# A two-layer transformer and state-space program: weights of the second layer loaded during attention, weight preparation moved inside each phase

**Profiler page.** One profiled execution on the slowest core, in us unless ns is written; L12 is line 12 of the kernel. 1 busy time (PEld: TensorE's weight loads), 2 busy tenths in 40 slices (PEclk: granted clock), 3 DMA queues, 4 the chain that ended last, 5 costly groups with the idle time before them and its releaser, 6 DMA issues. The chain is left out here.

```text
span 2625.2 us, 39867 instructions
## 1 busy us (share of the span) xinstructions
PE 2217.7 (84%) x13956; PEld 1037.1 (40%) x13956; DVE 1855.0 (71%) x4540; ACT 1458.5 (56%) x2779; POOL 1453.0 (55%) x1312
## 2 busy tenths in 40 slices
PE   2689988988988998998898984689999999998487
PEld 1223323323323332332332322356656666665343
DVE  5777776776777777777677732378778877787487
ACT  2166566566566656656656662465565565654164
POOL 2365665665666566566556540355565655555266
PEclk9799999999999999999999996799999999999699
DMA  3221112112111111211211101000000000000121
GB/s 112 53 47 45 37 37 53 32 32 51 37 37 41 45 37 33 57 25 39 51 37 26 44 5 44 6 13 9 13 13 9 17 9 13 13 5 5 35 58 45
DMA packets 73286, 86.91 MB, mean 33 GB/s; under 512 B 9216, under 2 KB 59520, under 8 KB 72960
## 3 DMA queue, kind: packets, MB, share of 16 engines
q1 hardware_dynamic: 73088, 84.37, 12.8%
HBM read 21.16 MB, written 12.58 MB: 13 GB/s over the span
## 5 line engine op out<-in xcount | busy, mean ns | idle before, releaser
L320 DVE TENSOR_REDUCE mS<-ps 128x1 f32<-128x512 f32 x1024 | 676.9, 681 | 301.8 <-PE ps L655 297.5
L452 ACT ACTIVATE pr<-ps 128x512 f32<-128x512 f32 x1024 | 585.7, 597 | 388.0 <-PE ps L639 368.1
L518 POOL TENSOR_TENSOR prs<-pr 128x512 f32<-128x512 f32 x384 | 488.0, 1291 | 247.5 <-ACT pr L452 247.5
L639 PE MATMUL ps<-qst,kst 97*128 97x512 f16 x1024 | 396.8, 391 | 54.0 <-ACT pr L452 52.8
L655 PE MATMUL ps<-kst,qst 96*128 96x512 f16 x1024 | 400.0, 392 | 37.2 <-DVE mS L320 26.4
L677 PE MATMUL ps<-pr,vt 128*32 128x512 f32 x2048 | 278.7, 617 | 0.0
L639 PEld LDWEIGHTS ps<-qst,kst 97*128 97x128 f16 x1024 | 99.0, 98 | 418.1 <-ACT pr L452 308.1
L522 POOL TENSOR_TENSOR terms<-terms 128x512 f32<-128x512 f32 x128 | 162.9, 1272 | 88.7 <-DVE terms L313 88.7
L313 DVE TENSOR_TENSOR terms<-ps,rope 128x512 f32<-128x512 f32 x256 | 173.2, 678 | 35.0 <-POOL lo L527 29.9
L527 POOL TENSOR_TENSOR lo<-terms,hi 128x512 f16<-128x512 f32 x128 | 148.4, 1159 | 76.9 <-ACT hi L432 76.9
L655 PEld LDWEIGHTS ps<-kst,qst 96*128 96x128 f16 x1024 | 101.0, 99 | 151.3 <-DVE mS L320 81.3
(11 more groups left out here) (264 smaller groups left out, 4558.2 us busy)
## 6 DMA issues: line engine op xcount, KB each, us to landing
qst<-hi SPq DMA_DIRECT2D x128, 128.0 KB, 2.4
kst<-hi SPq DMA_DIRECT2D x128, 128.0 KB, 2.4
qst<-lo SPq DMA_DIRECT2D x64, 128.0 KB, 2.4
kst<-lo SPq DMA_DIRECT2D x64, 128.0 KB, 2.4
x<-in_q SPq DMA_DIRECT2D x16, 256.0 KB, 2.8
rope<-in_rope SPq DMA_DIRECT2D x1, 4096.0 KB, 12.6
x<-yold SPq DMA_DIRECT2D x16, 256.0 KB, 2.5
m_x<-x SPq DMA_DIRECT2D x16, 256.0 KB, 2.8
```

What stands on the lines that cost most here:

```text
L320: v.tensor_reduce(mS[:, b % 2, t, s:s + 1], ps[:, 2 + n % 2, :], AX, ALU.max).then_inc(S["s_read"], 1)
L452: a.activation(pr[:, s % 2, g, :], ps[:, g % 2, :], ACT.Exp, scale=ATT_SCALE).then_inc(S["exp"], 1)
L518: g.tensor_tensor(prs[:, c, :], pr[:, 0, c, :], pr[:, 1, c, :], ALU.add).then_inc(S["prs"], 1)
L639: mm(ps[:, g % 2, :], kst[:, h, P * kt:P * kt + P], qst[:, h, :], start=True, stop=True).then_inc(S["st"], 1)
```

**Timings so far.**

- median of 3 runs: 2628.72 us (2628.07 to 2629.76)
- the profiled execution's own time: 2626.98 us
- its span in the profile: 2625.2 us
- mean granted TensorE clock (1.0 is full): 0.948
- busy share of the span: PE 84%, DVE 71%, ACT 56%, POOL 55%

**Task.**

```python
x = x + 0.5 * _L0_ffn_ref(_layernorm(x), theta, phi, theta_noise, phi_noise)   # sqrt((x cos)^2 + (x sin)^2)
x = x + _L0_attn_ref(_layernorm(x), Wq, Wk, Wv, Wo)                            # 16 heads, rope, softmax
x = x + 0.5 * _L0_ffn_ref(_layernorm(x), theta, phi, theta_noise, phi_noise)
x = x + 0.5 * _L1_ffn_ref(_layernorm(x), gate_w, gate_b, expert_w, expert_b)
x = x + _L1_attn_ref(_layernorm(x), W_in, A_log, dt_bias, B_norm_bias, C_norm_bias, W_out)  # state-space scan
x = x + 0.5 * _L1_ffn_ref(_layernorm(x), gate_w, gate_b, expert_w, expert_b)

def _L1_ffn_ref(x, gate_w, gate_b, expert_w, expert_b):
    gate = jnp.einsum('bsd,ed->bse', x, gate_w) + gate_b
    _, idx = jax.lax.top_k(gate, 2)
    counts = jnp.zeros((8,), dtype=x.dtype).at[idx.reshape(-1)].add(1.0)     # over all tokens of all sequences
    expert_out = jax.nn.relu(jnp.einsum('bsd,ehd->bseh', x, expert_w) + expert_b)
    return jnp.einsum('bseh,e->bsh', expert_out, counts) / idx.size
```

**Patch.** Layer 0's loads and its preparation of weights become part of the attention phase: the first sequence is loaded second, its norm goes ahead of the split of `wq`, `wk`, `wv`, and raw weights wait in tiles of the phase that are not yet in use. Layer 1's weights are loaded into the place of the rope table, by DMAs issued in iteration 17 of the attention phase. The blocks that load layer 1 and that scale the experts are gone; their work stands at the head of the mixer phase and the last phase. In the last phase the sum is turned after expert 7 instead of 5, the negated mean moves from VectorE to GpSimd, and 6 sequences are loaded ahead instead of 8.

```diff
 # attention phase, queue of DMAs
-                sp.dma_start(x8[:, 0:NT, :], q_in[0].rearrange("(t p) d -> p t d", p=P)).then_inc(S["x_in"], 16)
-                sp.dma_start(w["rope"][:], rope_in).then_inc(S["rope_in"], 16)
+                sp.dma_start(ang, ins["angles"]).then_inc(S["angles_in"], 16)
+                sp.dma_start(x8[:, 0:NT, :], ins["q"][0].rearrange("(t p) d -> p t d", p=P)).then_inc(S["x_in"], 16)
+                sp.dma_start(w["ident"][:], ins["ident"]).then_inc(S["ident_in"], 16)
+                for n in given:
+                    sp.dma_start(given[n], ins[n]).then_inc(S["loaded"], 16)
+                sp.dma_start(w["rope"][:], ins["rope"]).then_inc(S["rope_in"], 16)
                 for i in range(ITERATIONS):
+                    if i == BATCH + 1:
+                        sp.wait_ge(S["pair_free"], 4 * NG * BATCH)
+                        for dst, src in later:
+                            sp.dma_start(dst, src).then_inc(S["later"], 16)
...
 # attention phase, VectorE
+                def weights():
+                    dve.wait_ge(S["loaded"], 16 * len(given))
+                    wait(v.tensor_tensor(w["wo"][:, :, :], wo2[:, :, 0, :], wo2[:, :, 1, :], ALU.add))
+                    v.tensor_scalar(w["wo"][:, :, :], w["wo"][:, :, :], 1.0 / W_SCALE, None, ALU.mult)
+                    for name, f in full.items():
...
+                        wait(v.tensor_scalar(f, f, W_SCALE, None, ALU.mult))
+                        wait(v.tensor_copy(h, f))
+                        ins = v.tensor_tensor(l, f, h, ALU.subtract)
+                    ins.then_inc(S["weights"], 1)
...
+                        if i == 0 and q == AT["aggr1"] + 1:
+                            weights()
                         if i == 0 and q in ONES_AT:
...
 # mixer phase, VectorE (TensorE gets the matmul against ones, ScalarE the Exp of a_log, ahead of their loops)
+                dve.wait_ge(S["counted"], 1)
+                wait(v.tensor_reduce(share[:, :], ps[:, 7, 0:NT * TOPK * EXPERTS].rearrange("p (a e) -> p e a", e=EXPERTS),
+                                     AX, ALU.add))
...
+                v.tensor_tensor(ew["w"][:, :, :], w["ew"][:, :, :], share[:, :].rearrange(
+                    "p (e o) -> p e o", o=1).to_broadcast([P, EXPERTS, D]), ALU.mult).then_inc(S["ew"], 1)
+                dve.wait_ge(S["rate"], 1)
+                wait(v.tensor_scalar(w["a"][:], w["a"][:], -1.0, None, ALU.mult))
...
 # last phase
-    AHEAD, OUT = 8, 2
+    AHEAD, OUT = 6, 2
...
-                    v.tensor_scalar(nmean[:, k, :], mv[:, k, :, 0], -1.0, None, ALU.mult)
                     v.tensor_scalar(veps[:, k, :], mv[:, k, :, 1], LN_EPS, None, ALU.add).then_inc(S["var"], 1)
...
+                shares()
                 statistics(0)
+                weights()
                 statistics(1)
...
                     pool.wait_ge(S["var"], all_of("var", b))
+                    g.tensor_scalar(nmean[:, k, :], mv[:, k, :, 0], -1.0, None, ALU.mult)
...
+                pe.wait_ge(S["ew"], 1)
...
-                        if e == 5 and b:
+                        if e == 7 and b:
                             turn_sum(b - 1)
```

More of the change, by code:

```diff
@@ L81, with attention_phase @@
 HEAD_GROUPS = 6
-def attention_phase(nc, q_in, rope_in, x3_out, w, cnt_acc):
+def attention_phase(nc, ins, x3_out, w, cnt_acc, later):
     with ExitStack() as ctx:
@@ L134, in attention_phase @@
                  "pv", "den", "norm", "wo", "x2", "v", "dve", "x_out", "ones",
-                 "xnh", "xnl", "v_ps", "prs", "dn", "dd", "o", "shift", "rope_in")
+                 "xnh", "xnl", "v_ps", "prs", "dn", "dd", "o", "shift", "rope_in", "later",
+                 "angles_in", "ident_in", "loaded", "angles", "sin", "start", "weights")
         S = {n: ctx.enter_context(nc.semaphore("a_" + n)) for n in names}
@@ L142, in attention_phase @@
         assert nums[-1] - nums[0] + 1 == len(nums)
+        first, second = (pr[:, k].rearrange("p t n -> p (t n)") for k in range(2))
+        full = {"wq": first[:, 0:1024], "wk": first[:, 1024:1024 + 2 * KVD], "wv": second[:, 0:KVD]}
+        wo2 = second[:, 512:1536].rearrange("p (g c d) -> p g c d", g=NG, c=2)
+        ang = second[:, 1536:2048].rearrange("p (c d) -> p c d", c=4)
+        red, turns = (xnTo[:, 256 * k:256 * k + 256].rearrange("p (c d) -> p c d", c=2) for k in range(2))
+        given = {"wq": full["wq"].rearrange("p (g c n) -> p g c n", g=NG, c=2),
+                 "wk": full["wk"].rearrange("p (c n) -> p c n", c=2), "wv": full["wv"], "wo": wo2,
+                 **{n: w[n][:] for n in ("gwT", "gate_b", "iota")}}
         AT = ATTENTION_AT
@@ L241, in _ @@
                         sp.wait_ge(S["y_new"], i + 1)
-                        sp.dma_start(x8[:, 0:NT, :], q_in[i + 1].rearrange("(t p) d -> p t d", p=P)).then_inc(S["x_in"], 16)
+                        sp.dma_start(x8[:, 0:NT, :], ins["q"][i + 1].rearrange("(t p) d -> p t d", p=P)).then_inc(S["x_in"], 16)
                     if is_old(i):
@@ L256, in _ @@
                 sp.wait_ge(S["x_out"], 16 * BATCH)
+                sp.wait_ge(S["later"], 16 * len(later))
             @block.vector
@@ L351, in _, with wait @@
                 ONES_AT = (AT["aggr1"] + 1, AT["turn1"], AT["ffn"], AT["squares"], AT["aggr2"] + 1, AT["turn2"])
+                def wait(ins):
+                    dve.wait_ge(S["dve"], mark(ins))
+                def weights():
[3 more added lines that the diff above has]
+                    for name, f in full.items():
+                        flat = {"wq": "p g c n -> p (g c n)", "wk": "p c n -> p (c n)", "wv": "p n -> p n"}[name]
+                        h, l = (w[name][:, c].rearrange(flat) for c in range(2))
+                        wait(v.tensor_scalar(f, f, W_SCALE, None, ALU.mult))
+                        wait(v.tensor_copy(h, f))
+                        ins = v.tensor_tensor(l, f, h, ALU.subtract)
+                    ins.then_inc(S["weights"], 1)
+                v.memset(w["ones"][:, :], 1.0)
+                v.memset(cnt_acc[:, :], 0.0)
+                v.memset(w["minus_half"][:, :], -0.5).then_inc(S["start"], 1)
+                dve.wait_ge(S["angles_in"], 16)
+                wait(v.tensor_tensor(red, ang[:, 0:4:2, :], ang[:, 1:4:2, :], ALU.add))
+                wait(v.tensor_scalar(red[:, 0, :], red[:, 0, :], float(np.pi) / 2, None, ALU.add))
+                reduce_angle(v, wait, red, turns).then_inc(S["angles"], 1)
                 stats_done, div_done = [0], [0]
@@ L453, in exponentials @@
                                  scale=ATT_SCALE).then_inc(S["exp"], 1)
+                act.wait_ge(S["angles"], 1)
+                a.activation(w["csT"][:, :], red.rearrange("p c d -> p (c d)"), ACT.Sin).then_inc(S["sin"], 1)
                 for i in range(ITERATIONS):
@@ L528, in low @@
                                     hi[:, p // NG, p % NG, :], ALU.subtract).then_inc(S["lo"], 1)
+                pool.wait_ge(S["start"], 1)
                 for i in range(ITERATIONS):
@@ L577, in ffn @@
                 def ffn(i, k):
+                    if i == 0 and k == 0:
+                        pe.wait_ge(S["sin"], 1)
                     if k < 2:
@@ L621, in project @@
                         pe.wait_ge(S["xnl"], i + 1)
+                        if i == 0:
+                            pe.wait_ge(S["weights"], 1)
                         if is_old(i):
@@ L697, in denominators_directly @@
                     ins.then_inc(S["dd"], 1)
+                pe.wait_ge(S["ident_in"], 16)
                 for i in range(ITERATIONS):
@@ L778, in layout_p1, with layer0_tiles @@
     }
-def load_layer0(nc, ctx, ins, cnt_acc):
+def layer0_tiles(nc, ctx, rope):
     sb = lambda name, shape, dt=F32: ctx.enter_context(nc.sbuf_tensor(name, shape, dt))
-    w = {"rope": sb("rope", [P, 4, NG, SEQ]), "wq": sb("wq", [P, 2, NG, 2, P], F16),
+    return {"rope": rope, "wq": sb("wq", [P, 2, NG, 2, P], F16),
          "wk": sb("wk", [P, 2, 2, KVD], F16), "wv": sb("wv", [P, 2, KVD], F16), "wo": sb("wo", [P, NG, D]),
@@ L789, in load_layer0 @@
          "gate_b": sb("gate_b", [P, NT, EXPERTS]), "iota": sb("iota", [P, NT, EXPERTS])}
[L790 to L839, removed]
@@ L840, in load_layer0 @@
-    return w
 N_STATE, R, HP, M_HEADS = 64, 2, 8, 32
@@ L934, in expert_weights @@
[L934 to L941, removed]
-            def _(pe):
-                nc.tensor.matmul(pc[:, :], w["moves"][:, 1, :], cnt_acc[:, :], start=True, stop=True).then_inc(counted, 1)
-            @block.vector
-            def _(dve):
-                v, n = nc.vector, [0]
-                def wait(i):
-                    n[0] += 1
-                    i.then_inc(vd, 1)
-                    dve.wait_ge(vd, n[0])
-                dve.wait_ge(counted, 1)
-                wait(v.tensor_reduce(share[:, :], pc[:, :].rearrange("p (a e) -> p e a", e=EXPERTS), AX, ALU.add))
-                wait(v.tensor_scalar(share[:, :], share[:, :], 0.5 * scale / (BATCH * SEQ * TOPK), None, ALU.mult))
```

(87 more changed lines are left out.)

**Outcome.** Change in run time: -1.1%.

The changed kernel took 2600.94 us (median of 4 runs, 2598.96 to 2601.90) against 2629.12 us for the kernel before in the same session: 28.2 us less, a ratio of 0.9892 with a 95% interval of 0.9875 to 0.9909. The profiled execution has a span of 2597.1 us where that of before had 2625.2, 28.1 us less, so its timeline can be split by stretches. Busy time has hardly moved (PE 2217.2, DVE 1857.5, ACT 1457.8, POOL 1456.4 us): what went is waiting.

What follows compares the result with a forecast made beforehand. No engine was taken as saturated at the start and two passages, where one chain runs alone; in the last phase VectorE is nearly always busy. Gains of 6.5, 14, 5.5 and 9 us sum to 35: 2594 us, between 2585 and 2605.

Steps and rivals of the forecast that it cites:

- Start: Kernel start: the norm's chain runs while weights land and are split, so the residual waits for VectorE alone; 6.5 us gained.
- Attention to mixer: Passage into layer 1: without the load and two barriers about 4 of 18.0 us remain; 14 us gained.
- Before the last phase: Passage from mixer to last phase: first load goes out earlier, scaling of experts lies under the norm's chain; 5.5 us gained.
- Inside the last phase: Last phase: sum turned after expert 7 removes VectorE's 13 waits of 0.73 us for an expert's matmul; 9 us gained.
- the granted clock: Attention and mixer: lower clock adds 2%, 50 us, ending near 2643 us; no own chance, 0.01 for any slower result.
- the waits of the last phase came back in another place: Last phase: its removed waits only reappear elsewhere, so the kernel ends near 2603 us; no chance of its own given.

**Why the time fell by 28 us and not by 35.**

The forecast was 2594 us, the measured time 2600.9, inside the range of 2585 to 2605, towards its slow end. **The main cause of the fall is waiting taken out of places where one chain of work ran alone:** by the profiles 5.4 us at the start, 14.0 between attention and mixer, 3.7 before the last phase and 4.0 inside it; 1.0 more appeared within attention. Of that last microsecond nothing is claimed: in five runs with edits elsewhere, or with only the layer 1 load taken out of attention, that phase ended 0.9 to 2.7 us later.

**Start: right.** The forecast was that the norm's chain would run while the weights land and are split, and that the residual would wait for VectorE alone: 6.5 us. It gave 5.4 (the residual at 28.92 us instead of 34.33). The weights landed 1.4 us later (11.43 against 10.05), with the sequence's load ahead of them in the queue, and the split took 8.8 us instead of 7.9, some of its steps now beside GpSimd's work.

**Attention to mixer: right.** 14 us forecast, 14.0 measured. From the start of the load to the first norm 18.0 us had gone by, and about 4 were to remain; 3.3 did, and 0.7 was lost again over the mixer's first experts. With only the load put back to the end of attention, the passage grew by 9.1 us and the kernel took 2607.9 us, where the kernel before took 2626.2. So the load is the larger part; the other 4.9 us belong to the barriers and to the preparation that now runs while the first sequence lands, and were not separated.

**Before the last phase: right in kind, 1.8 us too much.** 5.5 forecast, 3.7 measured. The scaling of the experts was to lie hidden under the norm's chain. It does lie beside it, but it slows it: the first negated mean and power on GpSimd took 1.12 and 1.57 us there, 0.23 and 1.04 for the second sequence. With the negated mean on VectorE instead, the power alone took 1.91 us and the passage was no shorter.

**Inside the last phase: the step that failed.** The forecast took 9 us for VectorE's 13 waits of 0.73 us for an expert's matmul, held up by the transpose of the sum that was now to come two experts later. It reckoned as if VectorE's order alone set the iteration of one sequence, and passed over the other edit there, the negated mean moved to GpSimd, as free. The waits did go, and the iteration fell only from 7.53 to 7.42 us (1.3 us in all; 2.7 more came in the drain after the last sequence). The reason is that GpSimd and ScalarE form a closed ring (two additions, negated mean, power, shift, normalisation, relus, and the next addition) which then takes 7.42 us. Three runs show it. With the sum turned early again, VectorE's wait came back and the iteration stayed at 7.46. With the ring opened, by putting the normalisation behind the relus, it fell to 6.85, where a second ring, of ScalarE and TensorE, sets it, and the kernel took 2593.4 us. With the negated mean back on VectorE, it fell to 6.77, and the kernel took 2593.8 us. (The kernel before took 2626.2 us beside the first two of these and 2629.1 beside the third.) That last figure is 0.76 us under the 7.53 of before: the forecast gain of the later turn was there to be had, and the moved negated mean took nearly all of it back, 0.20 us by itself and 0.44 by pushing the power behind VectorE's sum.

The size of that gain was right, but its path was not the one forecast. In the kernel before the same ring was already closed at 7.53 us: the power began 0.21 us later after the second addition, since it waited for VectorE's variance, and the shift took 0.73 us instead of 0.20, beside VectorE's sum. With the later turn and the negated mean on VectorE both are gone, 0.74 of the 0.76 us. That this comes to about VectorE's own wait of 0.73 is not explained by any run here, so the right size may be luck. At 6.77 us the ring still sets the pace: the chain of waits goes round it and through no other engine.

VectorE's full row hid this, before the change as well as after it. The first of its small operations on 128x4 elements takes 0.17 us by itself. In the kernel before, where it was the negated mean, it took 0.88; after, where it is the variance, 1.00, and it ended 0.02 us after GpSimd's addition that ran beside it (2535.00 and 2534.98): a wait that the profile counts as work. The forecast had left this contention as it was. The Trainium skill, "SBUF — State Buffer", section "Who interferes with whom", says that VectorE and GpSimd share a pair of ports to the on-chip memory as an exclusive lock: whoever issues first holds it for the whole instruction and the other is blocked, if VectorE's operation runs in a two-port mode or has two inputs there while GpSimd's reads there. This trace agrees where an addition of GpSimd or the sum of VectorE, which has two such inputs, came first: the power took 1.46 us where the sum had started 0.13 us before it. It does not where the power came first: with the negated mean back on VectorE the power started 0.07 us before the sum, and the sum still took its usual 0.69.

Of the forecast's two ways to end slower one did not come: the granted clock was 0.947, against 0.948 before, and from the mixer's first sequence to its end the lead stayed at 20.4 us. The other came for the most part. If only the waits of the last phase came back in another place, the kernel was to end near 2603 us; of 0.73 us an iteration only 0.11 was kept, and it ended at 2600.9.

**What to carry to other kernels.**

Preparation that stands between phases costs its full length. Putting its loads into the phase before and its arithmetic behind the first load gave 14.0 us at one passage here and 3.7 at the other, less where the arithmetic slowed the first norm's chain beside it. Inside a pipelined phase, a wait on the busiest engine is worth its length only if no ring through other engines has the same period: add up each ring that comes back to its start before pricing the wait. Moving a small operation to an engine with idle time costs when that engine's order lies on such a ring.

**What the runs showed of the hardware.**

An operation on 128x4 elements took 0.17 us on VectorE by itself and up to 1.00 beside a GpSimd addition of 128x512. GpSimd's power on 128x4 took 1.02 us by itself, 1.46 when VectorE's sum came first, and 1.91 beside the scaling of the experts. Fourteen DMAs of weights were issued about 0.5 us apart, and the phase that waited for them began 4.7 us after the last had been issued.
